# Attention pooling and a gated expert network on one core: exponentials left undivided until the features are copied out, parameter loads issued by GpSimd, a regrouped end of the first half, and unread TensorE products between its steps

**Profile.** The page is one execution under the profiler, slowest core; times in us unless marked ns, Lnnn a source line. Parts: engine busy times, 40 slices in busy tenths (PEclk is TensorE's granted clock), DMA queues, the critical chain, the costliest instruction groups (busy, mean ns, idle before and its releaser), DMA issues.

```text
span 593.6 us, 11283 instructions
## 1 busy us (share of the span) xinstructions
PE 514.3 (87%) x4191; PEld 416.1 (70%) x4191; DVE 482.8 (81%) x961; ACT 454.4 (77%) x1007; POOL 81.2 (14%) x118
## 2 busy tenths in 40 slices
PE   0456576666899999999999999899999999999995
PEld 0111121211878888878888888789999999999995
DVE  6989999998799898888999999765376767566753
ACT  5989999997699989888899899564555655565651
POOL 0000000001022030211212121111222222222200
PEclk9976777867799999999999999999999999999998
DMA  8999999999999999999889973545555665666520
GB/s 314 400 367 402 400 401 402 385 367 362 402 396 397 381 394 390 381 382 354 311 311 341 362 277 121 161 137 180 168 160 163 192 182 179 181 184 195 164 77 0
DMA packets 52339, 168.05 MB, mean 283 GB/s; under 512 B 4797, under 2 KB 5041, under 8 KB 52285
## 3 DMA queue, kind: packets, MB, share of 16 engines
q1 hardware_dynamic: 36012, 100.88, 44.6%
q0 software_dynamic: 16128, 66.07, 33.9%
q10 hardware_dynamic: 144, 0.39, 0.2%
HBM read 167.32 MB, written 0.00 MB: 282 GB/s over the span
## 4 chain that ended last, share of the span: by engine, by line
PE 56%; DVE 22%; DMA 11%; issue 7%; ACT 2%; SPq 1%; ACTq 0%; DVEq 0%
PE z_ps L880 15%; PE z_ps L881 15%; PE z_ps L882 15%; DVE prod_out L631 14%; DMA xring<-in_r_x_dram 11%; PE feat_ps L942 5%; DVE wlo L619 4%; PE z_ps L911 4%; ACT copy_out L434 1%; DVE h_hi L687 1%; DVE h L707 1%; PE turn_ps L975 0%; SPq L360 0%; DVE score L631 0%; ACT whi L419 0%
## 5 line engine op out<-in xcount | busy, mean ns | idle before, releaser
L631 DVE CUSTOM_DVE_ANT_0 prod_out<-xring,aw_bc 128x768 bf16<-128x768 f32 x256 | 233.3, 946 | 6.9 <-DMA xring<-in_r_x_dram 6.3
L434 ACT ACTIVATE copy_out<-xring 128x768 bf16<-128x768 f32 x256 | 212.6, 832 | 9.9 <-DMA xring<-in_r_x_dram 8.9
L880 PE MATMUL z_ps<-feat_hi,whi 128*128 128x256 f32 x720 | 207.5, 288 | 2.5 <-DVE feat_lo L666 1.2
L881 PE MATMUL z_ps<-feat_lo,whi 128*128 128x256 f32 x720 | 204.6, 284 | 0.0
L882 PE MATMUL z_ps<-feat_hi,wlo 128*128 128x256 f32 x720 | 204.5, 284 | 0.0
L619 DVE TENSOR_TENSOR wlo<-wraw,whi 128x1152 fp32r<-128x1152 f32 x106 | 143.4, 1353 | 69.8 <-ACT whi L419 69.2
L419 ACT ACTIVATE whi<-wraw 128x1152 fp32r<-128x1152 f32 x106 | 122.8, 1159 | 56.5 <-PE z_ps L882 56.4
L880 PEld LDWEIGHTS z_ps<-feat_hi,whi 128*128 128x128 f32 x720 | 139.2, 193 | 4.0 <-DVE feat_lo L666 1.6
L881 PEld LDWEIGHTS z_ps<-feat_lo,whi 128*128 128x128 f32 x720 | 139.0, 193 | 0.0
L882 PEld LDWEIGHTS z_ps<-feat_hi,wlo 128*128 128x128 f32 x720 | 138.9, 193 | 0.0
L942 PE MATMUL feat_ps<-xring,pwin 128*32 128x384 f32 x1024 | 114.6, 586 | 19.2 <-ACT pwin L452 19.2
(11 more groups left out here) (102 smaller groups left out, 333.8 us busy)
## 6 DMA issues: line engine op xcount, KB each, us to landing
xring<-in_r_x_dram SPq DMA_DIRECT2D x128, 768.0 KB, 8.1
wraw<-in_L_rec_eW_dram POOLq DMA_DIRECT2D x90, 576.0 KB, 4.5
wraw<-in_L_rec_gW_dram POOLq DMA_DIRECT2D x16, 576.0 KB, 4.5
w2raw<-in_L_rec_eW_dram POOLq DMA_DIRECT2D x6, 576.0 KB, 7.4
aw_bc<-in_L_rec_aw_dram ACTq DMA_DIRECT2D x1, 384.0 KB, 5.5
w2raw<-in_L_rec_gW_dram SPq DMA_DIRECT2D x1, 48.0 KB
h<-in_L_rec_eb_dram SPq DMA_DIRECT2D x1, 24.0 KB
h<-in_L_rec_bn_g_dram SPq DMA_DIRECT2D x1, 24.0 KB
```

The costliest lines, as they stand in the source:

```text
L434: nc.scalar.activation(copy_out[:, t % 2, :], xring[:, r % RING_ROUNDS, j, i, :], ACT.Copy, accum_out=rowsum[:, r % 2, t:t + 1]).then_inc( ...
L631: nc.vector.tensor_tensor_reduce(out=prod_out[:, t % 2, :], in0=xring[:, r % RING_ROUNDS, j, i, :], in1=aw_bc[:, :], scale=1.0, scalar=0.0 ...
L880: nc.tensor.matmul(psum_tile, w_hi, a_hi, start=first, stop=False)
L881: nc.tensor.matmul(psum_tile, w_hi, a_lo, start=False, stop=False)
```

**Timings so far.**

- median of 3 runs: 595.87 us (595.14 to 596.85)
- the profiled execution: 595.4 us, of which the span is 593.6 us
- TensorE busy in the span: 514.3 us (87%)
- VectorE, ScalarE busy: 482.8 us (81%), 454.4 us (77%)
- mean granted TensorE clock: 0.94
- first unit's first product: 151.7 us after the span's start

**Computes.**

```
mask = x.sum(-1) != 0
scores = where(mask, einsum('bld,d->bl', x, aw), -inf)
p = softmax(scores, axis=-1)
feature = einsum('bl,bld->bd', p, x)                       # 512 x 768
g_h = relu(einsum('bd,hdk->bhk', feature, gW1) + gb1)
g_all = softmax(einsum('bhk,hke->bhe', g_h, gW2) + gb2)
gate = g_all[arange(b), D]                                 # 512 x 8
h1 = relu((einsum('bd,edk->ebk', feature, eW1) + eb1) * inv1 + bn1_b)
h2 = relu((einsum('ebk,eko->ebo', h1, eW2) + eb2) * inv2 + bn2_b)
rep = einsum('be,ebo->bo', gate, h2)
out = softmax((einsum('bo,hoc->bhc', rep, hW) + hb)[arange(b), D])
```

**Modification.** It has five parts.

1. The exponentials are placed and multiplied without being divided. `xring` has four more columns after the 768, the first of them set to 1, and the second half of each round's products takes 385 columns, so that column 384 of the PSUM tile accumulates the sum of the exponentials. `copy_rows` takes the reciprocal of that column and scales while it copies. `softmax_norm` is gone, and so are the sums that ScalarE took with the exponentials.
2. The 12 parameter loads are issued by GpSimd, after VectorE's second tile, and SyncE goes from round 3 to round 4 directly.
3. `gate_broadcast` reads the selector's column 128 times by a step of 0; `pick_gate` is gone.
4. The steps are regrouped. In the first stage `place_probs` stands after 5 tiles of ScalarE instead of 7 and `softmax_max` one tile earlier; `turn_scores` stands after 12 of the 16 products instead of 8 (in the last round but one still after 8). At the end of the stage VectorE takes the maximum before it spreads the parameters, and both copy the rows out before they take tiles of round 16. The first unit waits only for the first half of the features, the second unit for the rest. In the second stage `place_probs` stands ahead of its slot's first tile.
5. `keep_busy(n)` issues n products of the identity with itself into a bank that nobody reads: 4 ahead of `turn_probs` and 2 behind it in rounds 12, 13 and 14, and 3 on either side of the last `turn_features` of the stage.

```diff
-        xring = sb("xring", [P, RING_ROUNDS, CG, 2, DM])
+        xring = sb("xring", [P, RING_ROUNDS, CG, 2, DM + 4])
+        x_in = xring[:, :, :, :, 0:DM]
...
-            return (z_ps if b < CB else feat_ps)[:, g, 0:KU * P]
+            return z_ps[:, ZB - 2 + g, 0:KU * P] if b < CB else feat_ps[:, g, 0:KU * P]
...
+            pool.wait_ge(zeroed, 1)
+            pool.wait_ge(scored, 2)
+            for a, at, src in ((0, 0, eb1), (0, N1, bn1_g), (0, 2 * N1, eb2), (1, 0, bn1_b), (1, N1, bn2_g),
...
-                                                bias=neg_max[:, r % 2, h:h + 1], accum_out=expsum[:, h:h + 1])
+                                                bias=neg_max[:, r % 2, h:h + 1])
...
             def copy_rows(b):
-                act.wait_ge(feat_added, (b + 1) * BLOCK_ROUNDS)
-                nc.scalar.activation(rows[:, 0:DM // 2], feat_ps[:, 0, 0:DM // 2], ACT.Copy).then_inc(rows_a, 1)
+                act.wait_ge(norm_ready, b + 1)
+                nc.scalar.activation(rows[:, 0:DM // 2], feat_ps[:, 0, 0:DM // 2], ACT.Copy,
+                                     scale=norm[:, :]).then_inc(rows_a, 1)
...
             def copy_rows(b):
                 dve.wait_ge(feat_added, (b + 1) * BLOCK_ROUNDS)
-                nc.vector.tensor_copy(rows[:, DM // 2:DM], feat_ps[:, 1, 0:DM // 2]).then_inc(rows_b, 1)
+                if b:
+                    dve.wait_ge(rows_a, b)
+                nc.vector.reciprocal(norm[:, :], feat_ps[:, 1, DM // 2:DM // 2 + 1]).then_inc(norm_ready, 1)
+                dve.wait_ge(norm_ready, b + 1)
+                nc.vector.tensor_scalar(rows[:, DM // 2:DM], feat_ps[:, 1, 0:DM // 2], norm[:, :], None,
+                                        ALU.mult).then_inc(rows_b, 1)
...
+            def keep_busy(n):
+                for _ in range(n):
+                    nc.tensor.matmul(z_ps[:, 1, 0:P], ident[:, :], ident[:, :], start=True, stop=True)
...
             for r in range(FIRST_ROUNDS):
+                if FIRST_ROUNDS - 1 > r >= BUSY_FROM:
+                    keep_busy(4)
                 turn_probs(r)
+                if FIRST_ROUNDS - 1 > r >= BUSY_FROM:
+                    keep_busy(2)
...
+            keep_busy(3)
             turn_features(1)
+            keep_busy(3)
             for s in range(SLOTS):
-                if s in (gate_at(c) for c in range(NCH)):
-                    pe.wait_ge(feat_ready, 2 * CB * (UNITS[s][0] + 1))
+                for c in range(NCH):
+                    if s - gate_at(c) in (0, 1):
+                        pe.wait_ge(feat_ready, 2 * CB * (c + 1) - 1 + s - gate_at(c))
```

More of the change, by code:

```diff
@@ L33 @@
 NATIVE = 3
+BUSY_FROM = 12
 THIRDS = 3
@@ L133, in rec_kernel @@
         ADD_SLOT = {unit_of(c, "c", q, 1) + 2: (c, q) for c in range(NCH) for q in range(E) if (c, q) != (NCH - 1, E - 1)}
-        PICK_SLOT = {unit_of(c, "c", q, 0): (c, q) for c in range(NCH) for q in range(E)}
+        GATE_SLOT = {unit_of(c, "c", q, 1): (c, q) for c in range(NCH) for q in range(E)}
         def gate_at(c):
@@ L196, in rec_kernel @@
         head_is = sb("head_is", [P, NBLK, H])
[L197 to L198 removed]
+        sel = sb("sel", [P, E], F32R)
         gl = sb("gl", [P, CB, E])
@@ L849, in _ @@
                     softmax_max(r - 1)
-                if third == 2 and FIRST_ROUNDS < r <= ROUNDS:
-                    softmax_norm(r - 1)
                 for c, q, half in H1_SLOT.get(s, ()):
@@ L936, in add_features @@
                 for i in range(2):
-                    if i and between is not None:
-                        turn_scores(between)
                     at = WIN - (4 * in_block + 2 * i)
                     for half in range(2):
+                        if between is not None and (i, half) == turn_at:
+                            turn_scores(between)
                         for j in range(CG):
-                            last = nc.tensor.matmul(feat_ps[32 * j:32 * j + 32, half, 0:DM // 2],
+                            last = nc.tensor.matmul(feat_ps[32 * j:32 * j + 32, half, 0:DM // 2 + half],
                                                     pwin[:, 2 * j + i, at:at + 32],
-                                                    xring[:, r % RING_ROUNDS, j, i, DM // 2 * half:DM // 2 * (half + 1)],
+                                                    xring[:, r % RING_ROUNDS, j, i,
+                                                          DM // 2 * half:DM // 2 * (half + 1) + half],
                                                     start=(in_block == 0 and i == 0),
```

102 lines of the change are left out of this document (42 added, 60 removed).

**Predicted.** Bound by the first unit's start, TensorE's work after it and few stalls; 5.0 us kept there plus VectorE's 3.3 make 8.3 off 595.4, 587.1, with 0.5 for the median 587.5; range 583.3 to 592.5.

**Effect.** Faster: a run takes 1.5% less time than it did.

| | kernel before | changed kernel |
|---|---|---|
| median of the runs, us | 595.5 (594.58 to 596.85, 4 runs) | 586.78 (586.69 to 587.03, 4 runs) |
| profiled execution / its span, us | 595.4 / 593.6 | 586.69 / 584.9 |
| first unit starts, us | 151.73 | 147.02 |
| ratio after / before | | 0.9852, 95% interval 0.9832 to 0.9873 |

One run of e6 (848.5 us, granted clock 0.57) and two of the kernel before beside the experiments (749.55 and 850.45 us) were in a slower state of the chip, and no median, ratio or comparison here holds them.

What follows compares the result with a forecast made beforehand.

Steps and rivals of the forecast that it cites:

- the sum's two terms: Whole kernel: 5.0 us kept from the earlier first unit plus 3.3 us of VectorE's second-stage work, 8.3 together.
- Parameter loads: First stage, 35 to 39 us: moving SyncE's twelve small loads brings x 1.8 us earlier, bounds 1.3 to 2.4.
- Last mask near 135.5: End of first stage: mask 2.8 us earlier, 1.8 from the loads and 1.0 from VectorE's dropped division.
- The last chain: From last mask to first unit: steps at full clock, then waiting for x, put the first unit near 144.8.
- Full clock in the first unit: First unit: it ran 4.6 us at half clock before; full clock from its start saves 2 us.
- Lead 8.9, of which the limit leaves 5.0: Behind the first unit: compute starting 8.9 us earlier runs into the full DMA; 5.0 us stay, bounds 3.5 and 8.9.
- VectorE's part: Second stage, 274 to 371.5 us: VectorE's dropped division work and TensorE's stalls give 3.3 us, bounds 2.1 and 4.7.
- (a): Behind the first unit: the DMA doesn't hold compute back, so 8.9 + 3.3 are won, 583.7 us; chance 0.10.
- (b): Last chain and first unit: clock stays at half, first unit only 3.9 us earlier, 588.9 us; chance 0.12.
- (c): Behind the first unit: the DMA gives back all but its own lead, 1.8 + 3.3, 590.8 us; chance 0.13.
- (d): Loads of x: ring rows 3088 bytes apart make each piece 10% longer, so slower, 600 us; chance 0.08.
- (e): Last chain set by something else, VectorE's 3.3 us eaten by waits for turned scores, 594 to 597 us; chance 0.05.

Runs made afterwards that it cites:

- e6: Changed kernel with the order of the first half's tail, and of a round's steps, as in the kernel before; 588.62 us, ratio 0.9879.
- e3: Changed kernel with its parameter loads back on SyncE behind round 3 of x; 587.93 us, ratio 0.9875.
- e7: Kernel before with the undivided exponentials alone, first unit waiting for half the features; old loads and order, no unread products or gate change; 590.93 us, ratio 0.9916.
- e1: Changed kernel without any unread TensorE products; 587.03 us, ratio 0.9860.
- e5: Changed kernel with only the first of the two tiles of every piece of x loaded in rounds 16 to 19; 587.19 us, ratio 0.9857.
- e12: Changed kernel without unread products in rounds 12 to 14 and with round 16's x not held behind the first weights; 587.82 us, ratio 0.9879.
- e2: Changed kernel with unread products only around the last turn of features, none in rounds 12 to 14; 586.65 us, ratio 0.9858.
- e4: Changed kernel with VectorE's reciprocal and multiplication once a round given back in the second stage only; 593.38 us, ratio 0.9963.

**Why the prediction was right, and where its steps were off.**

The time (587.5 forecast, 586.78 measured) and the sum's two terms held (5.3 for 5.0, 3.7 for 3.3). Inside the first, the loads' gain and the last mask failed and the limit hid it, and two other sizes came out right by errors that cancel, which is luck.

- **Parameter loads, forecast 1.8 us (1.3 to 2.4) of x.** Off. The hole was worth its 1.3, but 0.9 us of x was paid at 14 to 24 us, where the loads run now; 0.33 us was left at round 15's last piece (0.2 to 0.8 over all traces). I had priced the small loads' own time as something to hide, not as something that moves with them. The Trainium skill, "DMA: Bandwidth & Descriptors", "Issuing engines are not separate DMA queues", says such loads interleave on the same 16 engines and only the issuing time is saved. The trace agrees in kind, 365 GB/s beside them against 402, and the measured gain is below even the 1.3 that I had worked out by that rule. As an undo (e3) the part costs 1.4 us.
- **Last mask near 135.5.** Failed, 137.40. In this trace VectorE did what was forecast: it took round 15's last piece 0.29 us after landing, forecast 0.4, before 1.66. In the five other traces of this program it took it 0.98 to 1.48 us after. And the mask needs ScalarE's sums as well: ScalarE, 1.0 us behind that piece before, was 1.2 behind now, after the wait at 111.6 us, and 1.8 to 2.2 in the five others. The division's part was right: in e7, with the old order, the last mask came at 137.32, 0.86 us earlier, forecast 1.0 (five rounds at 0.3 would have made 1.5; the prediction doesn't say why it took 1.0). The order took 0.76 us or more of the rest back (e6), and the loads brought 1.5 less than forecast. The step asked of VectorE alone whether it would still be late, and not of ScalarE, and it put the new order of both at no cost.
- **The last chain, 9.3 us from mask to first unit.** Right in size, 9.62, by two errors that cancel. The forecast had the full clock, and 0.95 us of waiting for x (141.85 to 142.8). The clock was 0.57 from 138 to 142 us, which costs 1.27 us against the traces at full clock, and x wasn't waited for: it landed at 143.78 and was used at 144.91. Without the wait the forecast's steps give 8.35, and the traces at full clock took 8.35. (To the end of round 15's products its steps add up to 140.9, for which it has 141.1.)
- **Full clock in the first unit, 2 us.** Right in size, 2.04. Its cause was left to the unread products; e1 shows that the shorter wait alone does it. The products themselves neither gain nor cost anything that these runs can tell.
- **Lead 8.9, of which the limit leaves 5.0.** The lead was 6.76, not 8.9, by the failed step. The limit was right in place and size: 5.3 in round 17, with the waits for x that the prediction asked for. But the sum behind it, 5.5 of reserve and landings no later than before, held in neither term. The piece at the end of round 18 that it reads (175.94) landed at 177.89, 1.95 us later, and both engines took it at once; weights were asked for up to 5.5 us earlier (the sixth issue behind 150 us at 170.17 for 175.67). The reserve used up there is ScalarE's 6.96 us, not VectorE's 5.66: 6.96 less 1.95 are 5.0. And x isn't all of the limit: ScalarE's queue takes 1.1 us by itself (e5, e12), and the prediction had no term for it. Because the limit lies under both leads, the mask's 1.9 us cost little: e2, 1.3 us ahead of the changed kernel at the first unit, kept 0.3.
- **VectorE's part, 3.3 us (2.1 to 4.7).** Right: 3.7 from round 17 on in the changed kernel and 3.7 in e7, of which 2.1 is the stall at the end of x that vanished. Half a us of it came between 200 and 274 us, where the prediction looked for nothing: the lead grew from 5.3 in round 18 to 5.8 in round 23, in steps of 0.24. The same steps are in e7 and not in e4, so they are the division's, which held `turn_probs` back by 0.2 us in the kernel before. That e4 makes 6.6 of it is no gain I had forecast: it comes of having the lead.
- **Rivals.** (a), 583.7, is out: the changed kernel waits for x as forecast (1.1 and 0.7 us), and its lead of 6.76 was cut to 5.29. (b) is out for the first unit, whose clock was 1.00; the half clock that it has in the last chain did come, in part. (c) is out: 5.3 of the lead stayed, not 1.8. (d) is out: with rows of the ring 3088 bytes apart x came at 402 GB/s from 33 to 41 us, the same as before at 3072, and pieces 1.95 us apart. By the rule of the Trainium skill, "DMA: Bandwidth & Descriptors", "How a descriptor splits into AXI transactions", the transfers would have been 8% longer if each transaction cost alike; this trace shows no such loss, so here the measurement decides against that reading. The page tells of the reading side, and here it is the written side, in SBUF, that leaves the boundary. (e) is out by e6 and e7. TensorE had no wait that the view lists between 200 and 274 us, as the prediction asked.

**What to carry to other kernels.**

When a stage's lead is to be raised, list for each engine and for the DMA how far behind the input it runs, and take the second latest as the next bound: here VectorE was relieved, and ScalarE, which waits under the new order, set the mask; and x alone or ScalarE's sums alone were worth nothing behind the first unit, while x, ScalarE's and VectorE's work together gave 2.1 us. Moving small loads to another engine moves their transfers as well, so their own time has to be charged at the new place. And a part tested by giving it back to the finished kernel can look dearer (6.6 us) than the same part added to the old one (5.0 us), so both should be run. And where the clock falls in one execution and not in the next, compare a step over all traces that share its program: one trace had the mask 0.7 to 1.0 us earlier than the five others.

**What the runs showed of the hardware.**

- The granted clock fell after waits of TensorE of 2.99 us (kernel before, from 146.2), 3.8 us (e6, from 144.5) and 4.8 us (e7, to 149.2), and not after 1.0 us (e1, from 144.9). A stall of 2.2 us left it at 1.00 in the kernel before and was followed by half the clock in e4, so the wait's length alone doesn't tell. One program had the last chain at a clock of 0.57, 0.68 and 0.76 in three executions and at 1.00 in three others, 1.27 us apart.
- Unread products of 128 columns, two records each in the trace, began 0.22 to 0.23 us apart at the full clock (the three from 146.08 us on), as the prediction's estimate of 0.23 has it.
- Twelve small loads by GpSimd beside x lowered its rate from 402 to 365 GB/s over 10 us, with the DMA's share unchanged at 1.03 to 1.04.
- Tiles of x 3088 instead of 3072 bytes apart in SBUF changed nothing in x's rate: 402 GB/s and 1.95 us a piece both times.
- A stationary operand read by a step of 0 (`gate_broadcast`) took 279 ns a product against 280 before, and products of 385 columns 487 ns in the mean beside 492 of those with 384 (274 to 371.5 us).
